# Three attention layers: output projection in fp16 halves, with the rows split by ScalarE and GpSimd before they are turned

## The chip, the cores and the metric

One core of one Trainium2 chip. The metric is the device time of one execution of the whole program in microseconds (us).

## What is computed

Eight blocks in a row over x of 16 sequences, 128 tokens, 256 features: autocorrelation, a quantised FFN, windowed attention (layer 1), a slot FFN, full attention (layer 2), a receptance FFN, rotary attention (layer 3), and a routed FFN. The change touches the three attentions, which all have this shape (keys and values come from a second input; the mask is layer 1's alone):

```python
Q = (query @ Wq.T + bq).reshape(b, s, N_HEADS, HEAD_DIM).transpose(0, 2, 1, 3)
...
scores = jnp.einsum('bhqd,bhkd->bhqk', Q, K) * scale
scores = jnp.where(mask[None, None], scores, jnp.float32(-jnp.inf))
attn = jax.nn.softmax(scores, axis=-1)
out = jnp.einsum('bhqk,bhkd->bhqd', attn, V)
out = out.transpose(0, 2, 1, 3).reshape(b, s, D_MODEL)
return out @ Wo.T + bo
```

Everything is fp32; the result is added to x.

## The kernel before, in words

Each block is a phase with its own tiles and semaphores and a barrier at its end. `attention` (line 629) is built for layers 1, 2 and 3; layers 2 and 3 are "prepared": their keys and values were made earlier and are loaded. Inside a phase the order of the work is written out by hand, one in-order program per engine, and semaphores tie the programs together. A tile n is one sequence: 128 rows, 16 heads.

After a projection part, each engine runs a loop over n with the tiles staggered.

- TensorE (lines 965 to 982), iteration n: `weigh_values(n-2)` (probabilities times values, line 905), `maxima(n+1)` (scores in half precision, line 857; in layer 1 preceded by `add_window`, line 831), `turn_attended(n-3)` (two transposes of the normalised rows, line 920), `turn_sums(n-2)` (line 912), `turn_maxima(n)` (line 863), `output(n-4)` (the output projection, line 927), `scores(n)` (line 876) and `shift(n)` (subtracts the maxima inside PSUM, line 887).
- ScalarE (lines 1071 to 1081), iteration n: `exponentials(n-1, 0)` (line 1027), `sums_out(n-2)` (line 1039), `exponentials(n-1, 1)`, `maxima_out(n)` (line 1021), `attended_out(n-3)` (copies the turned rows out of PSUM, line 1034).
- VectorE (lines 1216 to 1227), iteration n: two `maxima(n+1, pair)` reductions (line 1152), `normalise(n-2)` (a reciprocal, line 1159, and a multiplication that writes `att`, line 1162), `add_output(n-4)` (adds the projection to X, line 1169) and `restate` (statistics, line 101).
- GpSimd: in layers 2 and 3 first eight casts of the queries to half precision (line 1251), each after its query copy (lines 1003, 1006); then for each n `add_bias(n)` (line 1245) and in layer 1 four selects that zero the masked probabilities (line 1266).

Two waits set the stagger: `maxima(n)` on TensorE waits for `prob_ready` at 2(n-2)+1, that is until `exponentials(n-2, 0)` has read its banks (line 849), and `exponentials(n, 0)` waits for `shifted` (line 1024). `turn_maxima(0)` (line 964) stands behind the last query copies (line 962) and the load of the output weights (line 963).

fp16 pairs are used elsewhere in this kernel already: a number is a high fp16 half and a low one, the rest, and `SPLIT = ((0, 0), (0, 1), (1, 0))` (line 43) lists the three products of halves that are summed; weights are scaled by `W_SCALE` (line 37) ahead of it. `Links` (line 59) lets an engine wait for its own last instruction.

Of the kernel before, what the change touches and what calls it, by code (L numbers as in the profile page):

```python
# [25 lines left out]
P = 128  # L26
# [602 lines left out]
def attention(nc, env, layer, windowed=False, rotary=False):  # L629
# [7 lines left out]
    with ExitStack() as ctx:  # L637
# [9 lines left out]
        ident_b = t.sb("ident_b", [P, P], BF16)  # L647
        slot_sel = t.sb("slot_sel", [P, HR, P], BF16)
# [16 lines left out]
        inv_sum = t.sb("inv_sum", [P, HR, R, 1])  # L665
        att = t.sb("att", [P, HR, R, DH])
        attT = t.sb("attT", [P, C, P])
# [4 lines left out]
        ps_a = ps[:, 7].rearrange("p (a n) -> p a n", a=2)  # L672
        ps_max = ps[:, 6].bitcast(BF16).rearrange("p (k i) -> p k i", i=2 * 32)[:, :, 2 * UNREAD:2 * UNREAD + P // H]
# [17 lines left out]
        att_link, att_ready = t.sem("att_link"), t.sem("att_ready")  # L691
# [86 lines left out]
        def _(pe):  # L778
# [112 lines left out]
            def weigh_values(n):  # L891
# [9 lines left out]
                enough(pe, att_ready, n)  # L901
# [13 lines left out]
            def turn_attended(n):  # L915
                pe.wait_ge(att_ready, n + 1)
                enough(pe, attT_ready, n)
                enough(pe, out_added, n - 1)
                for c in range(C):
                    last = pe.transpose(ps_a[:, 0, c * P:(c + 1) * P], att[:, 2 * c:2 * c + 2].rearrange("p j r d -> p (j r d)"), ident[:])  # L920
                last.then_inc(att_turned, 1)

            def output(n):
                pe.wait_ge(attT_ready, n + 1)
                enough(pe, out_added, n)
                for c in range(C):
                    last = pe.matmul(ps_a[:, 1], attT[:, c], wo[:, c], start=c == 0, stop=c == C - 1)
# [35 lines left out]
            pe.wait_ge(w_in[WO], 16)  # L963
# [22 lines left out]
        def _(act):  # L986
# [43 lines left out]
            def attended_out(n):  # L1030
# [3 lines left out]
                act.activation(attT[:], ps_a[:, 0].rearrange("p (c q) -> p c q", c=C), ACT.Copy).then_inc(attT_ready, 1)  # L1034
# [36 lines left out]
            for n in range(1, B + 3):  # L1071
# [8 lines left out]
                if n >= 3:  # L1080
                    attended_out(n - 3)

        @block.vector
        def _(dve):
# [7 lines left out]
            def prepare_rest():  # L1092
# [8 lines left out]
                dve.tensor_copy(ident_b[:], ident[:])  # L1101
                dve.tensor_copy(slot_sel[:], slot_of_row[:].unsqueeze(2).to_broadcast([P, HR, P])).then_inc(made_consts, 1)
# [52 lines left out]
            def normalise(n):  # L1155
                link = Links(dve, att_link, 1, n)
                dve.wait_ge(sums_turned, n + 1)
                dve.wait_ge(maxT_ready, min(n + 3, B))
                link(dve.reciprocal(inv_sum[:], ps_sums[:, :, :, DH:DH + 1]))
                link.done()  # L1160
                enough(dve, att_turned, n)
                dve.tensor_tensor(att[:], ps_sums[:, :, :, 0:DH], inv_sum[:].to_broadcast([P, HR, R, DH]),
                                  ALU.mult).then_inc(att_ready, 1)
# [2215 lines left out]
```

## Time and profile before

| | us |
|---|---|
| runs of the program, median (lowest to highest of 3) | 1998.34 (1996.85 to 2001.65) |
| profiled execution, first to last instruction | 1995.7 |
| TensorE busy in it | 1803.9 |
| VectorE busy | 1473.1 |
| ScalarE busy | 1151.3 |
| GpSimd busy | 427.6 |

The profiled execution's own time stands as its span; the runs also hold what lies around the first and the last instruction. Engines in the rows: PE is TensorE (PEld its weight loads), DVE is VectorE, ACT is ScalarE, POOL is GpSimd, SP issues loads. L927 is line 927. Busy times of consecutive matmuls overlap, since they are pipelined. The output projection's two fp32 matmuls per tile stand in the trace as four instructions.

### The profile page before, as it was taken

How to read it: one execution, taken by the hardware profiler on the slowest of the kernel's cores; microseconds unless marked ns; L12 is line 12 of the kernel's file. 1: busy time of each engine (PE TensorE's matmuls, PEld its weight loads, DVE VectorE, ACT ScalarE, POOL GpSimd, SP SyncE). 2: the span in 40 equal slices, each digit the busy share in tenths (PEclk: the TensorE clock that was granted, in tenths of full speed). 3: DMA queues.
4: the chain of work that ended last, by engine and by line, in shares of the span. 5: the costliest groups of instructions: out<-in, count | busy, mean ns of one | idle time of the engine just before them, and what ended most of it. 6: DMA issues, size and time to landing. Idle time of an engine off the chain costs nothing. (4 is left out here: it accounts for less than half of the span.)

```text
span 1995.7 us, 40905 instructions
## 1 busy us (share of the span) xinstructions
PE 1803.9 (90%) x15928; PEld 1322.2 (66%) x15928; DVE 1473.1 (74%) x3017; ACT 1151.3 (58%) x1946; POOL 427.6 (21%) x484
## 2 busy tenths in 40 slices
PE   7959988897798999999999999997889798699997
PEld 6944456575366666666666777775667376698886
DVE  6986877666777777777777777668666777688885
ACT  3534884655355566666666666553653565387774
POOL 0000500360025422222000000001100210166564
PEclk9979999997899999999999999998999899799999
DMA  6120321002122222222100000004000402678884
GB/s 223 45 89 11 111 101 54 2 3 96 43 96 95 81 77 83 81 79 83 38 22 22 22 1 1 1 1 161 3 23 1 164 3 74 210 239 254 242 255 113
DMA packets 102399, 164.81 MB, mean 83 GB/s; under 512 B 14912, under 2 KB 75392, under 8 KB 101024
## 3 DMA queue, kind: packets, MB, share of 16 engines
q1 hardware_dynamic: 85696, 124.52, 18.4%
q0 software_dynamic: 16512, 37.68, 6.6%
q8 instruction: 128, 2.10, 0.4%
q14 instruction: 63, 0.52, 0.1%
HBM read 126.24 MB, written 38.03 MB: 82 GB/s over the span
## 5 line engine op out<-in xcount | busy, mean ns | idle before, releaser
L2792 PE MATMUL sl_ps_eo<-sl_w,sl_hT 128*128 128x256 f16 x3072 | 353.2, 273 | 0.8 <-DVE sl_hT L3086 0.7
L2769 PE MATMUL sl_ps_h<-sl_slot_inT,sl_w 128*128 128x512 f16 x1536 | 340.6, 380 | 6.6 <-ACT sl_h L2912 6.6
L2792 PEld LDWEIGHTS sl_ps_eo<-sl_w,sl_hT 128*128 128x128 f16 x3072 | 298.6, 98 | 35.8 <-DVE sl_hT L3086 1.3
L2912 ACT ACTIVATE sl_h<-sl_ps_h,sl_b1T 128x512 f32<-128x512 f32 x256 | 175.5, 687 | 178.2 <-PE sl_ps_h L2769 162.4
L2769 PEld LDWEIGHTS sl_ps_h<-sl_slot_inT,sl_w 128*128 128x128 f16 x1536 | 150.3, 98 | 184.4 <-ACT sl_h L2912 9.1
L3086 DVE TENSOR_TENSOR sl_hT<-sl_h,sl_hT 128x512 f16<-128x512 f32 x256 | 180.3, 706 | 94.6 <-ACT sl_hT L2915 90.2
L1152 DVE TENSOR_REDUCE at_neg_max<-at_ps 128x8 bf16<-128x1024 f32 x96 | 113.1, 1219 | 64.0 <-PE at_ps L857 64.0
L2289 PE MATMUL mo_ps_h<-mo_xgT,mo_w 128*128 128x256 f16 x1104 | 126.0, 275 | 2.6 <-issue 1.4
L2300 PE MATMUL mo_ps_eo<-mo_w,mo_hT 128*128 128x256 f16 x1104 | 124.3, 273 | 0.5 <-DVE mo_y L2541 0.5
L1027 ACT ACTIVATE at_probT<-at_ps 128x1024 f32<-128x1024 f32 x96 | 97.8, 1022 | 46.6 <-PE at_ps L887 46.6
L3100 DVE SCALAR_TENSOR_TENSOR sl_result<-sl_ps_eo,sl_b 128x256 f32<-128x256 f32 x128 | 54.3, 424 | 94.9 <-PE sl_ps_eo L2792 91.1
L2289 PEld LDWEIGHTS mo_ps_h<-mo_xgT,mo_w 128*128 128x128 f16 x1104 | 107.5, 99 | 18.6 <-issue 4.6
L1251 POOL CAST at_QT_half<-at_QT 128x1024 f16<-128x1024 f32 x16 | 18.1, 1131 | 459.5 <-ACT at_QT L1006 430.3
L2300 PEld LDWEIGHTS mo_ps_eo<-mo_w,mo_hT 128*128 128x128 f16 x1104 | 107.1, 98 | 12.8 <-issue 0.8
L2409 POOL DMA_INDIRECT out<-mo_y_scaled,mo_to_i x46 | 82.9, 1802 | 97.0 <-DMA out<-mo_y_scaled,mo_to_i 54.1
L2915 ACT ACTIVATE sl_hT<-sl_h 128x512 f16<-128x512 f32 x128 | 80.6, 629 | 4.1
L2891 ACT ACTIVATE sl_combT<-sl_ps_lt 128x512 f32<-128x512 f32 x32 | 19.1, 597 | 110.0 <-PE sl_ps_lt L2748 110.0
L2364 ACT ACTIVATE mo_h<-mo_ps_h,mo_b 128x256 f32<-128x256 f32 x184 | 76.8, 475 | 4.2 <-PE mo_ps_h L2289 2.9
L1704 PE MATMUL qf_ps<-qf_xqT,qf_w_inT 128*128 128x512 f16 x288 | 66.8, 394 | 8.6 <-DVE qf_xqT L1960 6.2
L1245 POOL TENSOR_TENSOR X<-X,at_bo 128x256 f32<-128x256 f32 x48 | 35.0, 730 | 159.9 <-DVE at_neg_max L1152 157.3
L2517 DVE CAST mo_hT<-mo_h 128x512 f16<-128x512 f32 x92 | 39.3, 427 | 38.8 <-ACT mo_h L2364 38.8
L2905 ACT ACTIVATE sl_slot_inT<-sl_ps_in 128x512 f16<-128x512 f32 x64 | 38.1, 597 | 50.6 <-PE sl_ps_in L2757 50.1
(478 smaller groups left out, 3836.5 us busy)
## 6 DMA issues: line engine op xcount, KB each, us to landing
mo_w_raw<-in_L_ffn_W SPq DMA_DIRECT2D x46, 1024.0 KB, 8.5
sl_w_in<-in_L_ffn_w SPq DMA_DIRECT2D x16, 1024.0 KB, 5.3
value_rows<-sl_xn POOLq DMA_DIRECT2D x32, 256.0 KB, 2.3
at_v<-value_rows SPq DMA_DIRECT2D x8, 1024.0 KB, 13.4
sl_xn<-keys POOLq DMA_DIRECT2D x16, 256.0 KB, 3.0
sl_xn<-values POOLq DMA_DIRECT2D x32, 128.0 KB, 2.5
mo_b<-in_L_ffn_b SPq DMA_DIRECT2D x23, 128.0 KB, 4.2
keys<-qf_w_inT SPq DMA_DIRECT2D x10, 256.0 KB, 2.1
```

The lines of the kernel that those rows point to most:

```text
L1027: act.activation(probT[:, n % 2, 2 * pair:2 * pair + 2].rearrange("p r j q -> p r (j q)"), ps[:, at:at + 2], ACT.Exp, scale=SCALE).then_in ...
L1152: dve.tensor_reduce(neg_max[:, n % 2, 2 * pair:2 * pair + 2, 0:HR], ps[:, at:at + 2].rearrange("p r (j k) -> p r j k", j=HR), AX.X, ALU.ma ...
L1704: last = pe.matmul(pair(q)[:, g], w_inT[:, w, i, k, c * P:(c + 1) * P], xqT[:, x, k, tokens], start=(k, a) == (0, 0), stop=(k, a) == (C - ...
L2289: last = pe.matmul(ps_h[:, q % 3, j % 2], w1_of(m, wp)[:, k, j * P:(j + 1) * P], xgT[:, m % 2, xp, k], start=(k, a) == (0, 0), stop=(k, a) ...
L2300: last = pe.matmul(ps_eo[:, s, 0:D], hT[:, m % 2, hp, j, s * P:(s + 1) * P], w2_of(m, wp)[:, j], start=(j, a) == (0, 0), stop=(j, a) == (H ...
L2364: act.activation(h[:, q % 2, j % 2], ps_h[:, q % 3, j % 2], ACT.Relu, bias=b1[:, m % WB, j:j + 1], scale=1.0 / W_SCALE).then_inc(h_ready, 1)
L2409: pool.indirect_dma_start(env.out, bass.IndirectOffsetOnAxis(ap=to_i[:, q:q + 1].bitcast(U32), axis=0), y_scaled[:, m % 2, s], None, compu ...
L2769: last = pe.matmul(ps_h[:, j % 2], w1[:, e % 2, w, k, j * P:(j + 1) * P], slot_inT[:, q % 2, x, k].rearrange("p b s -> p (b s)"), start=(k ...
L2792: last = pe.matmul(ps_eo[:, b % 2, 0:D], hT[:, hp, j, b * P:(b + 1) * P], w2[:, e % 2, w, j], start=(j, a) == (0, 0), stop=(j, a) == (HJ - ...
L2912: act.activation(h[:, j % 2], ps_h[:, j % 2], ACT.Gelu, bias=b1T[:, q // G4, j:j + 1], scale=1.0 / W_SCALE).then_inc(h_ready, 1)
L2915: act.activation(hT[:, 0, j], h[:, j % 2], ACT.Copy).then_inc(h_high, 1)
L3086: dve.tensor_tensor(hT[:, 1, j], h[:, j % 2], hT[:, 0, j], ALU.subtract).then_inc(h_split, 1)
```

## The change

The normalised rows `att` (128 x 256, fp32) are split before they are turned: ScalarE copies them to fp16 (high), GpSimd subtracts (low). TensorE turns both halves with an fp16 identity, four transposes of 128x128 for two, into one PSUM area read as fp16; ScalarE copies out 128x512 fp16 for 128x256 fp32. The output projection does, for each of the two halves c of the features, three products of fp16 halves in place of one fp32 matmul. GpSimd makes the weights' halves once per layer in three instructions, and TensorE waits for these in place of the weights' load. GpSimd's masks of layer 1 move behind the next tile's bias add.

```diff
+        ident_h = t.sb("ident_h", [P, P], F16)
...
+        wo_scaled = t.sb("wo_scaled", [P, C, D])
+        wo_parts = t.sb("wo_parts", [P, 2, C, D], F16)
         att = t.sb("att", [P, HR, R, DH])
-        attT = t.sb("attT", [P, C, P])
+        att_parts = t.sb("att_parts", [P, 2, HR, R, DH], F16)
+        attT = t.sb("attT", [P, 2, C, P], F16)
...
+        ps_attT = ps_a[:, 0].bitcast(F16).rearrange("p (a c q) -> p a c q", a=2, c=C)
...
             def weigh_values(n):
...
-                enough(pe, att_ready, n)
+                enough(pe, att_link, 2 * n)
...
             def turn_attended(n):
                 pe.wait_ge(att_ready, n + 1)
...
-                for c in range(C):
-                    last = pe.transpose(ps_a[:, 0, c * P:(c + 1) * P], att[:, 2 * c:2 * c + 2].rearrange("p j r d -> p (j r d)"), ident[:])
+                for a in range(2):
+                    for c in range(C):
+                        last = pe.transpose(ps_attT[:, a, c], att_parts[:, a, 2 * c:2 * c + 2].rearrange("p j r d -> p (j r d)"), ident_h[:])
...
             def output(n):
...
-                    last = pe.matmul(ps_a[:, 1], attT[:, c], wo[:, c], start=c == 0, stop=c == C - 1)
+                    for i, (x, w) in enumerate(SPLIT):
+                        last = pe.matmul(ps_a[:, 1], attT[:, x, c], wo_parts[:, w, c], start=(c, i) == (0, 0), stop=(c, i) == (C - 1, 2))
...
-            pe.wait_ge(w_in[WO], 16)
+            pe.wait_ge(wo_ready, 1)
             turn_maxima(0)
...
-                act.activation(attT[:], ps_a[:, 0].rearrange("p (c q) -> p c q", c=C), ACT.Copy).then_inc(attT_ready, 1)
+                act.activation(attT[:], ps_attT, ACT.Copy).then_inc(attT_ready, 1)
+
+            def attended_high(n):
+                act.wait_ge(att_link, 2 * (n + 1))
+                enough(act, att_turned, n)
+                act.activation(att_parts[:, 0], att[:], ACT.Copy).then_inc(att_high, 1)
...
                 if n >= 3:
                     attended_out(n - 3)
+                if 2 <= n < B + 2:
+                    attended_high(n - 2)
...
+                dve.tensor_copy(ident_h[:], ident[:])
...
             def normalise(n):
-                link = Links(dve, att_link, 1, n)
+                link = Links(dve, att_link, 2, n)
...
                 link(dve.reciprocal(inv_sum[:], ps_sums[:, :, :, DH:DH + 1]))
+                enough(dve, att_ready, n)
+                link(dve.tensor_tensor(att[:], ps_sums[:, :, :, 0:DH], inv_sum[:].to_broadcast([P, HR, R, DH]), ALU.mult))
                 link.done()
-                enough(dve, att_turned, n)
-                dve.tensor_tensor(att[:], ps_sums[:, :, :, 0:DH], inv_sum[:].to_broadcast([P, HR, R, DH]),
-                                  ALU.mult).then_inc(att_ready, 1)
...
-                dve.tensor_tensor(t.X[:, n], t.X[:, n], ps_a[:, 1], ALU.add).then_inc(out_added, 1)
+                dve.scalar_tensor_tensor(t.X[:, n], ps_a[:, 1], 1.0 / W_SCALE, t.X[:, n], ALU.mult, ALU.add).then_inc(out_added, 1)
...
-            for n in range(B):
-                add_bias(n)
...
+            def output_weights():
+
+                pool.wait_ge(w_in[WO], 16)
+                pool.tensor_scalar(wo_scaled[:], wo[:], W_SCALE, None, ALU.mult).then_inc(wo_link, 1)
+                pool.wait_ge(wo_link, 1)
+                pool.tensor_copy(wo_parts[:, 0], wo_scaled[:]).then_inc(wo_link, 1)
+                pool.wait_ge(wo_link, 2)
+                pool.tensor_tensor(wo_parts[:, 1], wo_scaled[:], wo_parts[:, 0], ALU.subtract).then_inc(wo_ready, 1)
+
+            def attended_low(n):
+                pool.wait_ge(att_high, n + 1)
                 if windowed:
...
+                    pool.wait_ge(masked, min(4 * (n + 2), 4 * B))
+                pool.tensor_tensor(att_parts[:, 1], att[:], att_parts[:, 0], ALU.subtract).then_inc(att_ready, 1)
+
+            def mask(n, pair):
+                pool.wait_ge(bo_added, min(n + 2, B))
+                enough(pool, att_ready, n - 1)
+                pool.wait_ge(prob_ready, 2 * n + pair + 1)
...
+            output_weights()
+            for n in range(B + 2):
+                if n < B:
+                    add_bias(n)
+                if windowed and 1 <= n <= B:
+                    mask(n - 1, 0)
+                    mask(n - 1, 1)
+                if n >= 2:
+                    attended_low(n - 2)
```

`output_weights` stands behind the eight query casts of layers 2 and 3. The body of `mask` is that of the old loop.

## Rows read from the trace of the kernel before

**Rows 1.** The page's first line.

```profile
span 1995.7 us, 40905 instructions
```

**Rows 2.** Stages: window, length, each engine's busy us, clock (1.00 full), DMA, GB/s.

```profile
390.00:445.00 55.00, 53.65 (x1056) 40.93 (x1054) 39.28 (x65) 33.23 (x52) 34.80 (x52) 1.00 0.01 3
1402.00:1407.00 5.00, 4.72 (x73) 4.00 (x72) 2.19 (x2) 1.30 (x2) 0.72 (x1) 0.66 0.01 3
1592.00:1600.00 8.00, 5.67 (x138) 4.55 (x138) 4.71 (x4) 4.81 (x7) 2.18 (x4) 1.00 0.02 3
```

**Rows 3.** Timeline of TensorE, layer 1: start, duration, operation, count, idle before and releaser.

```profile
405.00 1.08 PE L927 MATMUL at_ps<-at_wo,at_attT 128*128 128x256 f32 x4
406.01 1.15 PE L876 MATMUL at_ps<-at_QT,at_KT 32*128 32x256 f32 x16
406.98 0.40 PE L887 MATMUL at_ps<-at_neg_maxT,at_slot_sel 32*128 32x128 bf16 x16
```

**Rows 4.** Timeline of ScalarE, the same iteration: two tiles' first exponentials.

```profile
402.18 1.02 ACT L1027 ACTIVATE at_probT<-at_ps 128x1024 f32<-128x1024 f32 x1 [0.86 <-PE at_ps L887]
...
407.42 1.03 ACT L1027 ACTIVATE at_probT<-at_ps 128x1024 f32<-128x1024 f32 x1 [0.86 <-PE at_ps L887]
```

**Rows 5.** Timeline of VectorE, the same iteration.

```profile
404.36 2.35 DVE L1152 TENSOR_REDUCE at_neg_max<-at_ps 128x8 bf16<-128x1024 f32 x2 [1.48 <-PE at_ps L857]
...
406.91 0.42 DVE L1162 TENSOR_TENSOR at_att<-at_ps,at_inv_sum 128x256 f32<-128x256 f32 x1
```

**Rows 6.** Timelines of ScalarE and VectorE, layer 2, one iteration.

```profile
1434.62 1.02 ACT L1027 ACTIVATE at_probT<-at_ps 128x1024 f32<-128x1024 f32 x1 [0.86 <-PE at_ps L887]
...
1436.24 2.36 DVE L1152 TENSOR_REDUCE at_neg_max<-at_ps 128x8 bf16<-128x1024 f32 x2 [0.94 <-PE at_ps L857]
```

**Rows 7.** Line 1152 in each layer's loop: shortest/median/longest ns, first to last start.

```profile
L1152 DVE TENSOR_REDUCE at_neg_max<-at_ps x25: 1211/1224/1225, 378.4 to 441.1; 128x8 bf16<-128x1024 f32 x25
...
L1152 DVE TENSOR_REDUCE at_neg_max<-at_ps x25: 1211/1224/1225, 1407.6 to 1465.1; 128x8 bf16<-128x1024 f32 x25
...
L1152 DVE TENSOR_REDUCE at_neg_max<-at_ps x25: 1214/1224/1225, 1600.6 to 1658.3; 128x8 bf16<-128x1024 f32 x25
```

**Rows 8.** Chain that ended last, routed FFN: start, us, fp16 matmuls of 128x256.

```profile
1927.97 5.24 PE mo_ps_eo L2300 x48
```

**Rows 9.** Timeline of ScalarE in the slot FFN, two copies in a row.

```profile
488.24 0.41 ACT L2856 ACTIVATE sl_slot_parts<-sl_slot_rows 128x256 f16<-128x256 f32 x1
488.55 0.60 ACT L2862 ACTIVATE sl_slotsT<-sl_ps_h 128x512 f16<-128x512 f16 x1
```

**Rows 10.** Timeline of GpSimd, layer 1: masks and bias add of a tile.

```profile
399.65 1.38 POOL L1266 TENSOR_SCALAR_AFFINE_SELECT at_probT<-at_probT 64x512 f32<-64x512 f32 x2 [0.20 <-ACT at_probT L1027]
401.20 0.73 POOL L1245 TENSOR_TENSOR X<-X,at_bo 128x256 f32<-128x256 f32 x1 [0.17 <-POOL at_probT L1266]
```

**Rows 11.** Timelines of TensorE and GpSimd at the loop's start, layers 2 and 3.

```profile
1397.63 0.23 PE L863 MATMUL at_ps<-at_ident_b,at_neg_max 128*128 128x128 bf16 x1 [0.92 <-ACT at_QT L1006]
...
1397.64 1.04 POOL L1251 CAST at_QT_half<-at_QT 128x1024 f16<-128x1024 f32 x1 [0.30 <-ACT at_QT L1006]
...
1591.00 1.04 POOL L1251 CAST at_QT_half<-at_QT 128x1024 f16<-128x1024 f32 x1 [1.97 <-ACT at_QT L1003]
...
1591.98 0.22 PE L863 MATMUL at_ps<-at_ident_b,at_neg_max 128*128 128x128 bf16 x1 [2.52 <-DVE at_neg_max L1152]
```

**Rows 12.** Lines 2968 and 2991 on GpSimd, slot FFN, as rows 7.

```profile
L2968 POOL CAST sl_xn<-sl_xn x16: 611/616/1488, 586.5 to 738.6; 128x512 f16<-128x512 f32 x16
...
L2991 POOL TENSOR_TENSOR sl_xn<-sl_xn x8: 1270/1328/2126, 585.1 to 679.1; 128x512 f32<-128x512 f32 x8
```

**Rows 13.** Timeline of TensorE at the end of layer 1's loop.

```profile
454.91 1.94 PE L905 MATMUL at_ps<-at_probT,at_v 128*32 128x128 f32 x32 [2.75 <-issue]
```

**Rows 14.** Timeline of TensorE: second weighing of layers 2 and 3.

```profile
1410.84 1.08 PE L905 MATMUL at_ps<-at_probT,at_v 128*32 128x128 f32 x32 [0.50 <-DVE at_att L1162]
...
1603.81 1.24 PE L905 MATMUL at_ps<-at_probT,at_v 128*32 128x128 f32 x32 [0.50 <-DVE at_att L1162]
```

More of the change, by code:

```diff
@@ L690, in attention @@
         pv_made, sumsT_ready, sums_turned = t.sem("pv_made"), t.sem("sumsT_ready"), t.sem("sums_turned")
-        att_link, att_ready = t.sem("att_link"), t.sem("att_ready")
+        att_link, att_high, att_ready = t.sem("att_link"), t.sem("att_high"), t.sem("att_ready")
+        wo_link, wo_ready = t.sem("wo_link"), t.sem("wo_ready")
         att_turned, attT_ready = t.sem("att_turned"), t.sem("attT_ready")
@@ L1243, in add_bias @@
                 if windowed:
-                    enough(pool, masked, 4 * n)
+                    enough(pool, masked, 4 * (n - 1))
                 pool.tensor_tensor(t.X[:, n], t.X[:, n], bo[:], ALU.add).then_inc(bo_added, 1)
@@ L1253, in _ @@
                 pool.wait_ge(ones_made, 2)
-            for n in range(B):
-                add_bias(n)
-                if windowed:
-                    pool.wait_ge(bo_added, n + 1)
-                    for pair in range(2):
-                        pool.wait_ge(prob_ready, 2 * n + pair + 1)
-                        for half in range(2):
-                            rows = slice(P // 2 * half, P // 2 * (half + 1))
-                            far = slice(P // 2 * (1 - half), P // 2 * (2 - half))
-                            heads = probT[rows, n % 2, 2 * pair:2 * pair + 2].rearrange("p r j q -> p (r j) q")[:, :, far]
-                            sign = 1 - 2 * half
-                            enough(pool, masked, 4 * n + 2 * pair + half)
-                            pool.affine_select(heads, heads, pattern=[[0, 2 * HR], [-sign, P // 2]], compare_op=ALU.is_ge, fill=0.0,
-                                               base=0, channel_multiplier=sign).then_inc(masked, 1)
+            def output_weights():
[5 more added lines that the diff above has]
+                pool.tensor_tensor(wo_parts[:, 1], wo_scaled[:], wo_parts[:, 0], ALU.subtract).then_inc(wo_ready, 1)
@@ new lines, in attended_low @@
+            def attended_low(n):
+                pool.wait_ge(att_high, n + 1)
+                if windowed:
+                    pool.wait_ge(masked, min(4 * (n + 2), 4 * B))
[4 more added lines that the diff above has]
+                pool.wait_ge(prob_ready, 2 * n + pair + 1)
+                for half in range(2):
+                    rows = slice(P // 2 * half, P // 2 * (half + 1))
+                    far = slice(P // 2 * (1 - half), P // 2 * (2 - half))
+                    heads = probT[rows, n % 2, 2 * pair:2 * pair + 2].rearrange("p r j q -> p (r j) q")[:, :, far]
+                    sign = 1 - 2 * half
+                    enough(pool, masked, 4 * n + 2 * pair + half)
+                    pool.affine_select(heads, heads, pattern=[[0, 2 * HR], [-sign, P // 2]], compare_op=ALU.is_ge, fill=0.0,
+                                       base=0, channel_multiplier=sign).then_inc(masked, 1)
```

## The prediction

> **What bounds the kernel now.** I looked first at the span [rows 1]: 1995.7 us; the table of busy times gives TensorE nine tenths of it. That share says nothing of the three attention layers that the change touches, so I took the stage view of their tile loops. In layer 1 TensorE is busy for 53.65 of 55 us at full clock [rows 2], which invites the thought that cheaper matmuls shorten the loop one for one. The timelines of one steady iteration [rows 3 to 6] show what closes the circle. ScalarE's first exponential of a tile starts at 402.18; when it is done TensorE may write the maxima of two tiles later into the freed banks, and VectorE's reduction of them starts at 404.36. TensorE then runs transposes, output projection, scores and shift without a hole, the shift ends at 407.38, and the next exponential starts at 407.42. One turn is 5.24 us, and the output projection lies on it. The reader should see a second chain in the same rows: VectorE goes from that reduction to the normalised rows, done at 406.91 + 0.42 = 407.33, only 0.09 us before the same exponential. Nothing joins the two there today.
>
> The loops' lengths come from the reductions' first and last starts [rows 7]: 25 of them, so 12 periods, make 62.7 us in layer 1 (5.23 each), 57.5 in layer 2 (4.79) and 57.7 in layer 3 (4.81).
>
> **The output projection.** Removed are two fp32 matmuls of 128x256 per tile, four instructions in the trace, from 405.00 to 406.01 [rows 3], so 1.01 us. Added are six in fp16; 48 of that shape take 5.24 us [rows 8], so 0.109 each and 0.66 together. TensorE gets back 0.35 us per tile. Two fp32 transposes become four fp16 ones, which I leave at nothing. If the relief set the period, 36 of the shown periods would give back 36 x 0.35 = 12.6 us.
>
> **The copy of the high half.** This is the term that decides. ScalarE is in order, and the new copy stands after the turned rows' copy of iteration n and ahead of the first exponential of tile n. It waits for the normalisation of tile n-2, the VectorE work that ended 0.09 us before that exponential. So the exponential, and through it the maxima matmul and the next reduction, now waits for VectorE. The new circle: exponential start to reduction start, 402.18 to 404.36, 2.18 us [rows 4, 5]; reduction start to normalised rows, 404.36 to 407.33, 2.97; a handover of 0.04, as between shift and exponential [rows 3, 4]; the copy until the next instruction may start, 0.31, from 488.24 to 488.55 for the same 128x256 fp32 to fp16 copy [rows 9]. Together 5.50 us in layer 1. In layers 2 and 3 there is no window matmul, and exponential to reduction is 1434.62 to 1436.24, 1.62 [rows 6], so the circle is 4.94. Over 12 periods: layer 1 12 x (5.50 - 5.23) = 3.3 us, layer 2 12 x (4.94 - 4.79) = 1.8, layer 3 12 x (4.94 - 4.81) = 1.6; the loops lose 6.7 us, though TensorE has less to do. Its own turn is then 5.24 - 0.35 = 4.89 in layer 1, 0.6 under the new circle, so the relief goes into idle time. Bounds: the copy could cost its whole 0.41 [rows 9], 0.10 x 36 = 3.6 us more; or it could be ready early enough to cost nothing, which is the first rival.
>
> **GpSimd's low half and masks.** The subtraction is a 128x256 tensor_tensor; the bias add of that shape takes 0.73 [rows 10]. It starts after the copy (0.04 + 0.41 after the normalised rows) and ends 1.2 us after them. TensorE wants the halves after its next maxima matmul, which starts no sooner than 0.35 + 1.02 (the exponential [rows 4]) = 1.37 after. I cost it at nothing; the exponential hides it, and if it came later the turning would wait, with the 0.6 us of TensorE's slack behind that. In layer 1 each GpSimd turn now has 0.73 add, 4 x 0.69 masks (1.38 for two [rows 10]), 0.73 low and four self-waits of 0.17 [rows 10]: 4.9 of 5.5 us. The masks are late next, with 0.6 us of room per turn before the weighing of the values waits for them.
>
> **Small edits.** The copy of the turned rows has twice the elements and takes 0.60, as 128x512 in fp16 out of PSUM does [rows 9]; ScalarE idles 0.86 us before the exponential [rows 4], which covers what it grows by. The residual add with a scale, the wait on the normalisation and the fp16 identity are VectorE work, and VectorE waits 1.48 us per tile for the maxima [rows 5]. Cost nothing.
>
> **The weights' split.** Three GpSimd instructions of 128x512 per layer, and TensorE waits for the last of them ahead of the first turn of maxima. In layer 1 GpSimd is idle long before, cost nothing. In layers 2 and 3 they queue behind the eighth cast of the queries, which itself waits for the last query copy. Before, TensorE turned the maxima at 1397.63 and 1591.98 while that cast ran until 1398.68 and 1592.04 [rows 11]. The cast of this size takes 0.61 and the tensor_tensor 1.33 [rows 12]. The scaling, which no row shows in this shape, lies between these two; I take the cast, also a one-input operation. So 0.61 + 0.17 + 0.61 + 0.17 + 1.33 = 2.89 us, and 0.17 to hand over: 3.06. TensorE goes on at 1401.74 and 1595.10, later by 4.1 and 3.1 us. Nothing else has work then, so all 7.2 us are on the path. Bounds: the longest of these in the trace are 1.49 and 2.13 [rows 12], up to 2.6 more per layer. VectorE has just finished its reductions there and waits for TensorE, so I take the medians; by the longest the sum would grow by 5 us, part of the third rival. The Trainium skill, GPSIMD Engine Reference, section Key points, says that GpSimd shares its SBUF interfaces with VectorE and contends with its instructions of two SBUF inputs; by that rule the long ones of these rows fell beside such work, and the third rival is what it would do here.
>
> **The clock.** After 2.75 us of waiting at the end of layer 1 32 matmuls took 1.94 us [rows 13] that take 1.08 elsewhere [rows 14]; layer 2's start holds a stretch granted 0.66, a mixture of 1.2 and 2.4 GHz, layer 3's none [rows 2]. From first turn of maxima to the second weighing layer 2 needs 1397.63 to 1410.84, 13.2 us, layer 3 1591.98 to 1603.81, 11.8 [rows 11, 14]: the low level costs 1.4. With TensorE idle for some 5 us I expect it in layer 3 too, plus 1.4; layer 2 pays it already. Bounds 0 and 2.8.
>
> **The tails.** The last outputs of each layer follow one another, so there the 0.35 counts, two or three times, against longer copies and the two new steps before the last turn: about -0.3 us per layer, -1.0 in all; bounds -3 and +2.
>
> **Sum.** 6.7 + 7.2 + 1.4 - 1.0 = +14.3 us: span 1995.7 to 2010.0. The runs' median, 1998.34, lies 2.6 above this span, with what is around it; the forecast is 1998.34 + 14.3 = 2012.6.
>
> **Rivals.** *ScalarE's idle time takes the copy, and TensorE sets the period* (faster). For it: 0.86 us of idle before each exponential and a TensorE without holes. Against it: the copy's input comes 0.09 us before the exponential's. It decides if the normalised rows come 0.6 us earlier than the rows show (407.42 - 0.35 - 0.31 - 0.04 = 406.72 instead of 407.33). Then -12.6 - 1.0 + 7.2 = -6.4, without the clock's term: 1991.9. *The split is hidden* (same): the weights landed early, and if something else held the first turn of maxima as long, only 6.7 - 1.0 = +5.7 would be left: 2004.0; against it, rows 11 show TensorE starting at once. *GpSimd becomes the bound* (slower still): if contention stretched its turn in layer 1 from 4.9 to 5.8 us and the split to its upper end, 12 x 0.3 + 5 = 8.6 more: 2021. That the change does not do as it says would need the fp16 rate to be missed; off the path, that moves nothing.
>
> **How the numbers follow.** Forecast 0.60, copy hidden 0.06, split hidden 0.12, GpSimd the bound 0.14, the rest, of unlisted waits, 0.08. This kernel can be told from no change beyond about 0.3%, 6 us: 1992.3 to 2004.3. Faster 0.05, from the first rival; same 0.13, of it 0.10 from the second, 0.01 from the first and 0.02 from the rest; slower 0.82. The range 2004 to 2021 reaches from the second rival to the third and leaves out the first and some of the rest.
>
> **What would show it.** In the changed profile: loops of about 66, 59 and 59 us over the same 12 periods; ScalarE's exponential following the high copy directly, the copy waiting for VectorE; TensorE with idle time in the loops; a first turn of maxima released by GpSimd 3 to 4 us later in layers 2 and 3; a low clock right after. Wrong would be a loop in which the exponential still waits for the shift, or a GpSimd that is done before the last query copy.

## The result and the profile after

The changed kernel's median is 2017.13 us in 4 runs (2014.95 to 2022.45), against 1999.99 for the kernel before in the same comparison: 17.1 us. The ratio given for it, 1.0119 with the 95% interval [1.0093, 1.0144], is larger than that of these two medians; on 1999.99 it makes 23.8 us. A second comparison with six of its runs gave 1.0109 [1.009, 1.0128], some 22 us on 1995.57, where the medians differ by 23.9. Forecast were 14.3 us. The profiled execution is 25.0 us longer than the one before; it is the slowest of the four.

The page of the changed kernel, the span and three of its groups (busy, mean ns of one | idle time of the engine ahead of it, and what ended most of that):

```profile
span 2020.7 us, 41528 instructions
...
L1168 DVE TENSOR_REDUCE at_neg_max<-at_ps 128x8 bf16<-128x1024 f32 x96 | 113.0, 1219 | 79.4 <-PE at_ps L863 79.4
...
L1035 ACT ACTIVATE at_probT<-at_ps 128x1024 f32<-128x1024 f32 x96 | 97.1, 1015 | 10.6 <-PE at_ps L893 10.6
...
L911 PE MATMUL at_ps<-at_probT,at_v 128*32 128x128 f32 x1536 | 52.2, 276 | 24.0 <-DVE at_att L1177 16.3
```

The exponentials (line 1035) hardly wait for the shift any more: 10.6 us in all. What they wait for now stands ahead of the copy before them. Timeline of ScalarE, layer 1, two neighbouring instructions, which answer to [rows 4]:

```profile
407.35 0.42 ACT L1047 ACTIVATE at_att_parts<-at_att 128x256 f16<-128x256 f32 x1 [0.89 <-DVE at_att L1177]
407.68 1.01 ACT L1035 ACTIVATE at_probT<-at_ps 128x1024 f32<-128x1024 f32 x1
```

Timeline of VectorE there, as [rows 5]:

```profile
404.34 2.35 DVE L1168 TENSOR_REDUCE at_neg_max<-at_ps 128x8 bf16<-128x1024 f32 x2 [1.60 <-PE at_ps L863]
...
406.89 0.43 DVE L1177 TENSOR_TENSOR at_att<-at_ps,at_inv_sum 128x256 f32<-128x256 f32 x1
```

The reader should see the foretold circle: 404.34 to 407.32 on VectorE, 0.03 to hand over, 0.33 of copy, and the exponential at 407.68, with no idle time ahead of it. The reductions' first and last starts in the three loops, as [rows 7]:

```profile
L1168 DVE TENSOR_REDUCE at_neg_max<-at_ps x25: 1212/1223/1225, 382.2 to 448.3; 128x8 bf16<-128x1024 f32 x25
...
L1168 DVE TENSOR_REDUCE at_neg_max<-at_ps x25: 1211/1223/1226, 1417.4 to 1476.7; 128x8 bf16<-128x1024 f32 x25
...
L1168 DVE TENSOR_REDUCE at_neg_max<-at_ps x25: 1214/1223/1225, 1618.6 to 1678.1; 128x8 bf16<-128x1024 f32 x25
```

12 periods take 66.1, 59.4 and 59.5 us, 7.0 more than before in all.

The start of layer 2, as [rows 11]: timeline of GpSimd after the eighth cast.

```profile
1401.59 1.04 POOL L1266 CAST at_QT_half<-at_QT 128x1024 f16<-128x1024 f32 x1 [0.30 <-ACT at_QT L1014]
1402.61 1.51 POOL L1273 TENSOR_SCALAR at_wo_scaled<-at_wo 128x512 f32<-128x512 f32 x1
1404.19 0.60 POOL L1275 CAST at_wo_parts<-at_wo_scaled 128x512 f16<-128x512 f32 x1
1404.88 1.15 POOL L1277 TENSOR_TENSOR at_wo_parts<-at_wo_scaled,at_wo_parts 128x512 f16<-128x512 f32 x1
```

Timeline of TensorE, the first turns of maxima and first scores of layers 2 and 3:

```profile
1406.13 0.26 PE L869 MATMUL at_ps<-at_ident_b,at_neg_max 128*128 128x128 bf16 x1 [5.46 <-issue]
...
1407.23 2.05 PE L882 MATMUL at_ps<-at_QT,at_KT 32*128 32x256 f32 x16
...
1607.19 0.27 PE L869 MATMUL at_ps<-at_ident_b,at_neg_max 128*128 128x128 bf16 x1 [6.06 <-POOL at_wo_parts L1277]
...
1608.30 2.05 PE L882 MATMUL at_ps<-at_QT,at_KT 32*128 32x256 f32 x16
```

TensorE starts 0.10 us after the split ends (1406.13 against 1404.88 + 1.15), and then works slowly: these scores take 2.05 us, in steady iterations 1.15 [rows 3]. The stages behind the two turns (columns as in [rows 2]) were granted 0.50 to 0.59 of the full clock, the lower of the two levels or nearly so, and here layer 3 has it too:

```profile
1406.00:1411.00 5.00, 3.20 (x54) 2.41 (x58) 2.36 (x2) 2.81 (x4) 1.43 (x3) 0.50 0.02 3
1411.00:1416.00 5.00, 5.00 (x73) 4.06 (x76) 2.35 (x2) 1.23 (x3) 0.72 (x1) 0.59 0.00 0
1607.00:1612.00 5.00, 3.13 (x53) 2.33 (x54) 2.36 (x2) 2.74 (x4) 1.49 (x3) 0.50 0.00 0
1612.00:1616.00 4.00, 4.00 (x37) 3.35 (x41) 2.35 (x2) 1.03 (x2) 0.72 (x1) 0.50 0.01 4
```

So that all kernels can be compared by piece (the experiments below explain their names), each layer is cut at instructions of its timelines: *wait* is from the start of tile 0's first reduction to the first turn of maxima, *start* from there to the first reduction of tile 3, *loop* the 12 periods to the first reduction of tile 15, *tail* from there to the end of the last output. *Rest* is the span less all these (and less 13.0 us of wait and start in layer 1, the same in all).

| one profile of each | span | loops 1, 2, 3 | waits 2, 3 | starts 2, 3 | tails 1, 2, 3 | rest |
|---|---|---|---|---|---|---|
| before | 1995.7 | 62.7, 57.5, 57.7 | 4.23, 2.49 | 9.97, 8.59 | 25.9, 20.5, 20.5 | 1712.6 |
| after | 2020.7 | 66.1, 59.4, 59.5 | 8.78, 6.02 | 11.23, 11.40 | 23.8, 20.9, 20.9 | 1719.6 |
| after again | 2019.6 | 66.1, 59.4, 59.5 | 8.77, 6.02 | 12.04, 9.65 | 25.4, 20.7, 21.2 | 1717.7 |
| late wait | 2005.5 | 66.1, 59.4, 59.4 | 4.23, 2.49 | 8.61, 8.59 | 25.4, 23.3, 21.3 | 1713.7 |
| copy alone | 1999.9 | 66.0, 59.3, 59.3 | 4.24, 2.49 | 8.60, 10.49 | 26.0, 20.5, 20.5 | 1709.6 |
| copy behind | 2015.3 | 62.7, 57.5, 57.7 | 8.77, 6.02 | 11.17, 11.29 | 25.3, 23.5, 23.5 | 1714.7 |
| copy behind, late wait | 2000.6 | 62.8, 57.6, 57.5 | 4.23, 2.49 | 9.96, 10.49 | 24.4, 21.6, 22.9 | 1713.6 |
| unscaled | 2013.9 | 66.1, 59.4, 59.6 | 7.86, 5.13 | 9.59, 10.99 | 25.4, 20.7, 21.3 | 1714.7 |
| hold | 2007.0 | 66.1, 59.4, 59.4 | 8.77, 6.02 | 10.50, 9.95 | 25.4, 21.2, 20.7 | 1706.5 |
| relief | 1985.0 | 61.5, 57.0, 56.7 | 4.23, 2.49 | 8.61, 10.58 | 23.0, 20.1, 19.7 | 1708.1 |
| between | 1994.2 | 59.5, 52.8, 52.8 | 8.78, 6.02 | 10.78, 11.32 | 22.7, 20.6, 22.7 | 1713.1 |
| between, late wait | 1981.8 | 59.5, 52.8, 52.8 | 4.23, 2.49 | 8.61, 10.50 | 22.7, 22.7, 21.6 | 1710.8 |
| before with between | 1988.0 | 62.4, 55.8, 55.8 | 4.23, 2.48 | 8.60, 9.95 | 22.9, 20.3, 20.2 | 1712.4 |
| relief with between | 1975.5 | 59.8, 53.1, 53.1 | 4.23, 2.49 | 8.60, 9.88 | 21.9, 19.2, 19.2 | 1710.9 |

Loops and waits repeat to some tenths from profile to profile; starts and tails do so to 2 us, and the rest, whose code is the same in all, to 13 us. Of the 25.0 us, loops are 7.0, waits 8.1, starts 4.1, tails -1.2, and 7.0 lie in that rest.

### The profile page after: what moved, and what is told of

The parts are those of the page before. It is cut to its first block and busy times, and to the rows that moved or that the text cites. A ratio compares the mean times of both kernels' runs of the same rounds, so it can differ in the third digit from the quotient of the medians.

```text
span 2020.7 us, 41528 instructions
## 1 busy us (share of the span) xinstructions
PE 1801.9 (89%) x16120; PEld 1325.4 (66%) x16120; DVE 1478.0 (73%) x3020; ACT 1174.6 (58%) x1994; POOL 463.2 (23%) x541
## 3 DMA queue, kind: packets, MB, share of 16 engines
q8 instruction: 130, 2.13, 0.4%
## 5 line engine op out<-in xcount | busy, mean ns | idle before, releaser
L1035 ACT ACTIVATE at_probT<-at_ps 128x1024 f32<-128x1024 f32 x96 | 97.1, 1015 | 10.6 <-PE at_ps L893 10.6
L911 PE MATMUL at_ps<-at_probT,at_v 128*32 128x128 f32 x1536 | 52.2, 276 | 24.0 <-DVE at_att L1177 16.3
## 6 DMA issues: line engine op xcount, KB each, us to landing
at_v<-value_rows SPq DMA_DIRECT2D x8, 1024.0 KB, 13.1
```

The costliest lines, as they stand in the source:

```text
L1035: act.activation(probT[:, n % 2, 2 * pair:2 * pair + 2].rearrange("p r j q -> p r (j q)"), ps[:, at:at + 2], ACT.Exp, scale=SCALE).then_in ...
```

## The experiments

Theory: three things cost, namely the copy in the circle, the weights' split in front of the first turn, and the low clock that TensorE's wait brings with it.

**The changed kernel again** (no edit).

> The changed kernel once more, beside the three that follow. Theory (sum by stages): the three attention layers took 21.5 us more in the first profile (starts of the loops 8.7 for the wait on the weights' split and 4.1 for what follows it at a low clock, loops 7.1, the rest of the layers 1.6), and the 3.5 us in the other blocks were chance; so 19 to 22 us more than the kernel before, ratio 1.010 to 1.011, and a second profile shows the same attention stages but other differences in the other blocks. Rival: the 4.4 us that the routed FFN took more belong to the change, since its first matmuls ran at a low clock; then this profile shows them again, and the ratio is 1.012 or more.

2019.42 us, ratio 1.0109 [1.009, 1.0128]: a little nearer to no change than the first comparison, but 22 us, not 14. The rival is half met: the ratio stays under its 1.012, but the routed FFN, from TensorE's first to last matmul, took 302.6 us before, 307.4 in the first profile and now 310.1. Over the profiles of the table it takes 302.6 to 304.9 in the three with the fp32 projection and 304.1 to 310.1 in the others; its granted clock is 0.96 where it takes 304.1 and 0.93 where it takes 310.1. Whether the change has a part in that, or chance alone, these profiles do not settle.

**Late wait.** The wait for the weights' halves stands where they are used:

```diff
-            pe.wait_ge(wo_ready, 1)
             turn_maxima(0)
...
             def output(n):
+                if n == 0:
+                    pe.wait_ge(wo_ready, 1)
```

> The wait of TensorE for the weights' halves moves from ahead of the first turn of maxima to ahead of the first output projection, four iterations later; nothing else differs. Theory: the wait was the whole of the loss at the loops' starts, with the low clock that followed it, so this kernel is 12 to 13 us faster than the changed one and 7 to 9 us slower than the kernel before (1.004), its loops still 66 us in layer 1 and 59.5 in layers 2 and 3 over 12 periods. Rival: something else holds the first turn of maxima nearly as long (the queue of casts on GpSimd, the query copies), so that at most 4 us come back.

2006.34 us, 1.0046 [1.003, 1.0062], so 13.1 under the changed kernel. The waits are back at 4.23 and 2.49. Timeline of TensorE, first turn and first scores of layer 2:

```profile
1398.12 0.23 PE L869 MATMUL at_ps<-at_ident_b,at_neg_max 128*128 128x128 bf16 x1 [0.92 <-ACT at_QT L1015]
...
1399.03 1.10 PE L882 MATMUL at_ps<-at_QT,at_KT 32*128 32x256 f32 x16
```

The scores take 1.10 again. The two stretches behind each of the two first turns:

```profile
1398.00:1403.00 5.00, 2.90 (x72) 2.44 (x73) 3.03 (x3) 3.57 (x5) 4.71 (x5) 1.00 0.01 3
1403.00:1407.00 4.00, 3.41 (x87) 2.63 (x86) 1.96 (x3) 2.16 (x4) 1.67 (x3) 1.00 0.00 0
1596.00:1601.00 5.00, 2.23 (x66) 1.78 (x67) 3.02 (x4) 3.50 (x4) 4.85 (x6) 1.00 0.00 0
1601.00:1606.00 5.00, 4.41 (x94) 3.56 (x94) 2.96 (x3) 2.50 (x4) 1.32 (x2) 1.00 0.01 3
```

The clock stays at its upper level while GpSimd casts and splits, busy for 4.71 and 4.85 us of each layer's first stretch; 8.1 us of waits went away, and with them 5.4 of starts against the first profile of the changed kernel, 4.5 against the second. In the times the wait's price is 13.1 us here, for 8.6 foretold; two more kernels below lose the same wait and give back 14.9 and 8.8, so 12 us on the mean of the three.

How much of it is the clock is less sure than the 8.1 of waiting, since the low level comes without this wait, too: the kernel before has 0.66 in layer 2's start [rows 2]. By the table, the two starts together take 20.6 to 22.6 us in the five profiles with the wait (21.9 on the mean; *hold* left aside) and 17.2 to 20.5 in the eight without it (18.8): 3 us.

**Unscaled.** The first of the three split instructions becomes a plain copy; the weights' scaling and its inverse are left out.

```diff
-                dve.scalar_tensor_tensor(t.X[:, n], ps_a[:, 1], 1.0 / W_SCALE, t.X[:, n], ALU.mult, ALU.add).then_inc(out_added, 1)
+                dve.scalar_tensor_tensor(t.X[:, n], ps_a[:, 1], 1.0, t.X[:, n], ALU.mult, ALU.add).then_inc(out_added, 1)
...
-                pool.tensor_scalar(wo_scaled[:], wo[:], W_SCALE, None, ALU.mult).then_inc(wo_link, 1)
+                pool.tensor_copy(wo_scaled[:], wo[:]).then_inc(wo_link, 1)
```

> The changed kernel with the weights' scaling as a plain copy on GpSimd in place of the multiplication by a constant, and the residual add with a factor of one (the scaling of the weights is left out). Theory: the multiplication costs 1.5 us on GpSimd where a copy of that size costs 0.6, so TensorE's first turn of maxima comes 0.9 us earlier in layers 2 and 3, about 2 us less in all. Rival: 1.5 us is what the first of the three instructions takes whatever it is (it waits for the weights' load or for its own start), and the copy takes 1.5 as well.

2018.58 us, 1.0112 [1.0071, 1.0153]; times that spread from 2006.09 to 2022.20 decide nothing about 2 us, the profile does. Timeline of GpSimd, layer 2:

```profile
1400.90 0.62 POOL L1273 COPY at_wo_scaled<-at_wo 128x512 f32<-128x512 f32 x1
1401.59 0.62 POOL L1275 CAST at_wo_parts<-at_wo_scaled 128x512 f16<-128x512 f32 x1
1402.29 1.15 POOL L1277 TENSOR_TENSOR at_wo_parts<-at_wo_scaled,at_wo_parts 128x512 f16<-128x512 f32 x1
```

0.62 us in the same place for 1.51, and both waits shorter by 0.9. The long first instruction is the multiplication's own price; that the first of a row takes long whatever it is, is ruled out.

**Hold.** TensorE's clock-holding matmuls ahead of its wait, 3 or 10 of them, become 18 and 20 more in layers 2 and 3:

```diff
-            hold_clock(pe, env, ps[:, 0, 0:P], 10 if rotary else 3)
+            hold_clock(pe, env, ps[:, 0, 0:P], 30 if rotary else 21 if prepared else 3)
```

> The changed kernel with 18 and 20 more of the matmuls that keep TensorE busy, ahead of the wait for the weights' halves in layers 2 and 3. Theory: the clock falls because TensorE stands idle there; held busy it stays at full clock, the first turn of maxima comes when it did (the split on GpSimd sets it), and from there to the third tile's reduction layers 2 and 3 take 8.6 us each instead of 11.2 and 11.4: 5 us less than the changed kernel. Rival: the 4.1 us after the wait come from GpSimd's late bias adds or the halves themselves, and stay.

2010.4 us, 1.0095 [1.006, 1.013]: not told apart from the changed kernel. The waits are the same 8.77 and 6.02, but most of TensorE's idle time in them is gone; ahead of the two first turns some is left:

```profile
1398.58 0.22 PE L869 MATMUL at_ps<-at_ident_b,at_neg_max 128*128 128x128 bf16 x1 [1.44 <-issue]
...
1598.80 0.22 PE L869 MATMUL at_ps<-at_ident_b,at_neg_max 128*128 128x128 bf16 x1 [1.59 <-issue]
```

The stages behind the first turns, two of layer 2 and two of layer 3:

```profile
1398.00:1403.00 5.00, 2.75 (x54) 2.10 (x58) 2.36 (x2) 2.81 (x4) 1.88 (x3) 0.67 0.02 3
1403.00:1408.00 5.00, 5.00 (x81) 4.12 (x84) 2.36 (x2) 1.51 (x3) 0.72 (x1) 0.64 0.00 0
1598.00:1603.00 5.00, 2.23 (x66) 1.78 (x67) 2.37 (x3) 3.50 (x4) 2.02 (x3) 1.00 0.02 3
1603.00:1608.00 5.00, 4.72 (x69) 4.05 (x73) 2.35 (x2) 1.30 (x3) 0.81 (x2) 0.66 0.01 3
```

Each layer's first stretch has a higher granted clock than in the changed kernel (0.67 and 1.00 for 0.50), but the second ones, at 0.64 and 0.66, still hold the low level. The starts are 10.50 and 9.95, where the changed kernel had 11.23 and 11.40, then 12.04 and 9.65. The mechanism that I assumed, that matmuls ahead of the wait keep the clock through the start, fell in this form; what a start without the last 1.44 and 1.59 us of idle time would do was not tried.

**Copy alone.** The kernel before, and ScalarE copies the rows to a tile that nothing reads, in the place of the new copy; VectorE's next multiplication waits for that copy.

```diff
                 if n >= 3:
                     attended_out(n - 3)
+                if 2 <= n < B + 2:
+                    attended_high(n - 2)
...
+                enough(dve, att_high, n)
```

> The kernel before with one thing added: ScalarE's copy of the normalised rows to fp16, at the place where the change has it, into a tile that nothing reads; the output projection is fp32 as before. Theory: the place of this copy alone closes the circle through VectorE, so the loops take what they take in the changed kernel, 66 us in layer 1 and 59 to 59.5 in layers 2 and 3 over 12 periods, 6 to 7 us slower in all (1.0033). Rival: ScalarE's 0.86 us of idle time takes the copy, and the loops stay at 62.7, 57.5 and 57.7.

2002.33 us, 1.0049 [1.0027, 1.0071]. The loops are 66.0, 59.3 and 59.3: with the fp32 projection the same as with the fp16 one. The copy alone makes the period, as the prediction had it. In the times it costs 9.1 us by the medians, for 6.6 of longer loops; the ratio's interval reaches from 5 to 14.

**Copy behind.** ScalarE's copy and GpSimd's low half move behind the next tile's first exponential, and TensorE turns the halves after its output; the wait at the start stays.

```diff
                 if n <= B:
                     exponentials(n - 1, 0)
+                if n >= 3:
+                    attended_high(n - 3)
...
                 if n >= 4:
                     output(n - 4)
+                if 3 <= n < B + 3:
+                    turn_attended(n - 3)
...
```

> The copy of the high half moves behind the first exponential of the next tile on ScalarE, the low half behind the first pair of masks on GpSimd, and TensorE turns the halves after the output projection instead of before it; the wait for the weights' halves stays. Theory: the copy ahead of the exponential made the circle of 5.50 and 4.95 us; without it TensorE sets the period, 4.9 us in layer 1 (59 us over 12 periods, 4 less than in the kernel before) and 4.8 in layers 2 and 3 (57.5, as in the kernel before). So 10 to 11 us faster than the changed kernel, and 9 to 12 us slower than the kernel before. Rival: GpSimd's low half or the longer copy of the turned rows made the loops longer; then the periods stay at 5.4 to 5.5 and 4.9.

2017.0 us, 1.0102 [1.0082, 1.0121]: a miss. The loops lost their 7 us, but no more; 62.7, 57.5 and 57.7 are those of before, and the relief of TensorE did not show. Five of the seven went into the tails of layers 2 and 3, 23.5 each for some 21. Timeline of TensorE at layer 3's end:

```profile
1689.51 1.44 PE L935 MATMUL at_ps<-at_wo_parts,at_attT 128*128 128x256 f16 x6 [1.41 <-DVE X L1184]
1690.74 0.63 PE L927 MATMUL at_ps<-at_ident_h,at_att_parts 128*128 128x128 f16 x4
...
1692.67 1.44 PE L935 MATMUL at_ps<-at_wo_parts,at_attT 128*128 128x256 f16 x6 [1.29 <-DVE X L1184]
```

The last turning stands behind the last output but one, which waits for VectorE's addition: one step more in a row, at a clock at which six matmuls take 1.44 instead of 0.82. How much of the longer tails is that step and how much the clock is not shown: the late wait has 23.3 in layer 2 without it.

**Copy behind and late wait together.**

> The two edits of the runs before together. Theory: both losses go, and what is left is TensorE's relief in layer 1's loop: 2 to 5 us faster than the kernel before (0.998), loops of 59, 57.5 and 57.5 us. Rival: the two edits do not add up, because a loop that starts earlier waits for the halves at the first output, and the kernel ends 2 us or more slower than the kernel before.

2002.14 us, 1.0031 [1.0016, 1.0046]: a miss too. 4.2 us under the late wait alone, 14.9 under the copy behind with the wait, and still slower than before.

**Relief.** The fp16 projection without a copy in the circle: TensorE turns the fp32 rows as before, and ScalarE's copy out of PSUM gives the high half. The rows' low half is left out of the result, and the third product takes the high half again; the wait is late.

```diff
-                pe.wait_ge(att_ready, n + 1)
+                pe.wait_ge(att_link, 2 * (n + 1))
...
-                        last = pe.matmul(ps_a[:, 1], attT[:, x, c], wo_parts[:, w, c], start=(c, i) == (0, 0), stop=(c, i) == (C - 1, 2))
+                        last = pe.matmul(ps_a[:, 1], attT[:, 0, c], wo_parts[:, w, c], start=(c, i) == (0, 0), stop=(c, i) == (C - 1, 2))
...
-                if 2 <= n < B + 2:
-                    attended_high(n - 2)
...
-                if n >= 2:
-                    attended_low(n - 2)
```

> The output projection in six fp16 matmuls alone: the normalised rows are turned in fp32 as before, ScalarE copies the turned rows to fp16 once, the product that wants the low half reads the high half again, and no row is split (the low half of the rows is left out of the result); the weights' halves are waited for at the first output. Theory: in layer 1 TensorE's turn sets the period, so its loop falls from 62.7 by up to 12 x 0.35 = 4.2 us; in layers 2 and 3 the chain through VectorE's normalisation and the weighing holds at 4.70 per tile, so these fall by at most 1.3 each: 4 to 7 us faster than the kernel before. Rival: the relief is spread over idle time everywhere, and the loops stay within 1 us.

1995.84 us, 1.0013 [1.0, 1.0027]; a miss in the times. The loops are 1.2, 0.5 and 1.0 us shorter than before, 2.7 in all, where 0.35 per tile would have made 12.6. What stops them? TensorE's timeline of the kernel *before* has a wait that the prediction left out, though [rows 14] show it; here are one iteration of layer 1 and one of layer 2:

```profile
407.44 1.08 PE L905 MATMUL at_ps<-at_probT,at_v 128*32 128x128 f32 x32
...
1434.78 1.08 PE L905 MATMUL at_ps<-at_probT,at_v 128*32 128x128 f32 x32 [0.19 <-DVE at_att L1162]
```

The weighing of the values (line 905) waits for the normalised rows of the tile before it, since both use one PSUM area. For layers 2 and 3 the expectation above counted on it, for layer 1 it did not. In layer 1 before, the weighing started 0.11 us after the rows (407.44 against 407.33 [rows 5]); over 12 periods that is 1.3 us, about all that the relief could win there. In the relief's own layer 1 it starts 0.09 us after them, and TensorE is idle until then:

```profile
402.92 0.43 DVE L1175 TENSOR_TENSOR at_att<-at_ps,at_inv_sum 128x256 f32<-128x256 f32 x1
...
403.44 1.08 PE L911 MATMUL at_ps<-at_probT,at_v 128*32 128x128 f32 x32 [0.32 <-issue]
```

Hence a new theory: whatever the projection costs, the date of the normalised rows sets a floor, in layer 1 through the copy 5.50 us, without it 5.11 by my sum (the relief's loop of 61.5 us makes 5.13).

**Between.** VectorE normalises between the two reductions, not after both; the wait at the start stays.

```diff
                 if n + 1 < B:
                     maxima(n + 1, 0)
-                    maxima(n + 1, 1)
                 if 2 <= n < B + 2:
                     normalise(n - 2)
+                if n + 1 < B:
+                    maxima(n + 1, 1)
```

> VectorE normalises tile n-2 between the two reductions of tile n+1 in place of after both; all else is the changed kernel. Theory (in the loops only the date of the normalised rows binds: through the high copy ahead of the exponential, 5.50 us per turn in layer 1, and without the copy through the weighing, which waits for the same rows, 5.11 us): the rows come 1.1 us earlier, both circles open, and TensorE sets the period by its own parts, 1.14 + 0.55 + 0.34 + 0.23 + 0.45 + 0.05 + 0.76 + 0.96 + 0.46 = 4.94 us in layer 1 and some 4.50 in layers 2 and 3: 12 periods of 59.3, 54 and 54 us, together 17 to 18 less than the changed kernel's 185. Time about 17 us under it, ratio to the kernel before 1.002 to 1.004. Rival (the second reduction, 0.7 us later, or GpSimd with 4.5 us of work per turn in layer 1, takes over as the bound): layer 1 stays at 62 us or more.

1997.83 us, 1.0017 [1.0, 1.0035]. The loops are 59.5, 52.8 and 52.8, 20 less than in the changed kernel. Timeline of VectorE, one iteration of layer 1:

```profile
405.93 1.23 DVE L1168 TENSOR_REDUCE at_neg_max<-at_ps 128x8 bf16<-128x1024 f32 x1 [1.00 <-PE at_ps L863]
407.12 0.26 DVE L1175 RECIPROCAL at_inv_sum<-at_ps 128x16 f32<-128x16 f32 x1
407.41 0.42 DVE L1177 TENSOR_TENSOR at_att<-at_ps,at_inv_sum 128x256 f32<-128x256 f32 x1
407.87 1.22 DVE L1168 TENSOR_REDUCE at_neg_max<-at_ps 128x8 bf16<-128x1024 f32 x1
```

ScalarE, the same place one iteration earlier:

```profile
402.99 0.41 ACT L1047 ACTIVATE at_att_parts<-at_att 128x256 f16<-128x256 f32 x1
403.75 1.02 ACT L1035 ACTIVATE at_probT<-at_ps 128x1024 f32<-128x1024 f32 x1 [0.35 <-PE at_ps L893]
```

And TensorE:

```profile
403.30 0.41 PE L893 MATMUL at_ps<-at_neg_maxT,at_slot_sel 32*128 32x128 bf16 x16
403.64 1.08 PE L911 MATMUL at_ps<-at_probT,at_v 128*32 128x128 f32 x32
404.92 0.62 PE L837 MATMUL at_ps<-at_window_b,at_ident_b 64*64 64x256 bf16 x8 [0.20 <-ACT at_probT L1035]
...
406.54 0.82 PE L935 MATMUL at_ps<-at_wo_parts,at_attT 128*128 128x256 f16 x6
407.30 1.15 PE L882 MATMUL at_ps<-at_QT,at_KT 32*128 32x256 f32 x16
408.26 0.41 PE L893 MATMUL at_ps<-at_neg_maxT,at_slot_sel 32*128 32x128 bf16 x16
```

The copy follows another ScalarE instruction at once, the exponential waits for the shift again, and the turn is 4.96 us (403.30 to 408.26) with one hole of 0.20. The circle is open, and GpSimd did not become the bound: in layer 1 it still idles 0.51 us ahead of a low half.

**Between and late wait.**

> As the run with the normalisation between the reductions, and TensorE waits for the weights' halves ahead of the first output instead of ahead of the first turn of maxima. Theory: the loops' 17 us and the start's 8 us are both won back; 12 periods of 59.3, 54 and 54 us against 62.7, 57.5 and 57.7 before, about 10 us less, of which a few may go to a lower clock at starts and tails: ratio 0.995 to 0.998, the first version faster than the kernel before. Rival (what the loops win is given back by the clock, as it was in the run where the copy stood behind the exponential): ratio 0.999 to 1.002.

1989.01 us, 0.9965 [0.9945, 0.9985]: faster than both kernels, as expected. Here the wait's removal gives 8.8 us, little more than the waits themselves.

**The kernel before with the same swap.**

> The kernel before with the normalisation between the two reductions, and nothing of the change. Theory (before, TensorE has no hole in its turn of 5.23 us, so earlier rows win nothing): loops 62.7, 57.5 and 57.7 us within 0.5, ratio 0.999 to 1.001. Rival (VectorE's chain held the period before, too): loops shorter by 1 us or more each, ratio under 0.998, and then what the last run wins would not be the fp16 projection's.

1989.89 us, 0.9978 [0.9965, 0.9992]. Here the rival was half right: layer 1 keeps its 62.4, but layers 2 and 3 lose 1.75 and 1.95 us. There the wait for the rows held the period before, not TensorE's own work alone.

**Relief with the same swap** (the result leaves out what relief does).

> The fp16 projection alone (rows turned in fp32 and copied out of PSUM as their high half only; the low half is left out of the result, and the product that would take it takes the high half again), with the normalisation between the reductions. Theory: without copy, low half and split in the loops, TensorE's turn is again the period: 59.6, 54 and 54 us, about 8 less than the 175.1 of the same kernel with both reductions first, as short as with the split, since that is hidden. Rival (the earlier rows do not open the circle): 61.5, 57.0 and 56.7 as there.

1983.55 us, 0.9948 [0.9927, 0.9969]; 59.8, 53.1 and 53.1: the loops of the full split to 0.3 us, so copy and low half are hidden once the rows come early.

The last four tell what the fp16 projection is worth. With early rows in both, it shortens the loops by 62.4 - 59.5, 55.8 - 52.8 and 55.8 - 52.8, together 8.8 us (0.24 per turn). The tails give back 3.6 (67.0 for 63.4). Without the split they are shorter, 60.3 in the relief with the swap, and 62.8 in the relief against the late wait's 70.0: in these profiles the split costs some 7 us in the tails. The spans differ by 6.2, but the medians by 0.9 only, and the two ratios overlap: that fp16 makes this kernel faster at all is not shown. The spans are those of single runs, with fp16 of one at 1983.53, well under its median, without it of one at 1989.70, at its median. Which term takes the rest is open. Its runs follow their mean granted clock, from 1980.21 us at 0.963 to 1993.85 at 0.954, while those of the swap without fp16 had 0.959 to 0.966; where in these runs the clock fell is not known.

## Why the prediction was right or wrong

The forecast of 14.3 us was too small: 17.1 and 23.9 by the two pairs of medians. The mechanism held, the loops' term too; what failed is the term of the clock, and less so the split's. One reading failed beside them without a price in the sum.

- *The circle through the copy*: right, by the step and by the size. 5.50 us per period were foretold for layer 1 and 5.50 measured; the three loops lost 7.0 us for 6.7 foretold, and the copy alone does the same (6.6).
- *"Nothing joins the two there today"*: wrong. The weighing waits for the normalised rows already; [rows 14] named them as its releaser. The sum survived, since the copy's circle was the longer one, but the relief of "36 x 0.35 = 12.6" and the first rival's 1991.9 did not stand: without the copy, the relief wins 2.7 us. And the 0.35 itself is 0.24 where the rows come early.
- *The first rival's condition*, rows that come 0.6 us earlier, is what the swap fulfils; TensorE's own turn was put at 4.89 and is 4.96.
- *The weights' split*: the step is right, the term too small. The scaling, placed "between these two" prices of 0.61 and 1.33 and taken at the lower, took 1.51, above both. The trace before has a row that bounds it from above: GpSimd's TENSOR_SCALAR of 128x2048 at line 1653 took 1.90. It gives no size, since four times the elements take only 1.26 times as long. The subtraction was cheaper, 1.15 for 1.33, and the gaps 0.08 for 0.17. The waits grew by 4.55 and 3.53 for 4.1 and 3.1.
- *The clock*: the step that failed, in "layer 2 pays it already". With the longer wait it pays more: layer 2's start grew by 1.3 us and layer 3's by 2.8, in the second profile 2.1 and 1.1; 3.1 to 4.1 us for 1.4, above the upper bound of 2.8. Removing the wait gave 13.1, 14.9 and 8.8 us back, 12.3 on the mean, for 7.2 + 1.4 foretold. With the 9.1 of the copy alone, for which 6.7 were foretold, these make 21.4 us, near the 22 of the second comparison; where the copy's time beyond its 6.6 in the loops lies is not shown.
- *GpSimd as the bound*: did not happen. Its turn in layer 1 has 4.5 us of work, not 4.9, and even a 4.96 us period leaves room. The low half takes 0.67 us (median 677 ns of 48), beside VectorE's work or not. The Trainium skill, GPSIMD Engine Reference, section Key points, warns of contention with VectorE's instructions of two SBUF inputs. The low halves do not test that, since beside them VectorE ran its statistics, which read one tile, or took one of its two operands from PSUM. The rows on which the third rival rested agree with it in part: the two casts of 1.49 us and the 2.13 [rows 12] did run beside a VectorE instruction on two SBUF tiles (1.95 us, line 3038), and line 1653 took 3.82 instead of 1.92 beside another (3.35 us, line 1970); but casts beside a third (line 3105) kept 0.61. The long scaling is no such case: it ran while VectorE stood idle, 0.00 us busy from 1402 to 1407.
- *The tails*: -1.2 and +0.4 in the two profiles for -1.0; the term is within their scatter.
- What remains, 5 to 7 us of the profiles' difference, lies in blocks with the same code. It is within the 13 us by which that piece differs among all the profiles, and 4.8 and 7.5 us of difference are the routed FFN's; how much of it comes from the change was not settled.

The median, 2017.13, lies within the range of 2004 to 2021 as it stands. On the 1998.34 that the forecast starts from, however, the first ratio makes 2022.1, just above the range, and the second 2020.1. The upper end was there for a GpSimd that becomes the bound and for the split's longest prices. GpSimd did not become it, and of these prices only the scaling's came; that the time lies near this end is owed to the clock's term and to what is not settled, so that it lies in the range by the median is in part luck.

## What to carry to other kernels

When a new instruction reads the output of one engine and stands ahead of the critical work of another, look up when that output is made, not how long the instruction takes: 0.33 us of copy cost 0.27 per turn in layer 1 with ScalarE idle 0.86. Before counting a relief, look for every wait that ends within some tenths of the one that binds, also those that the views show as nearly no idle time; here the better edit was to make the rows earlier, two moved lines. And put a wait where its data are used: a wait at a start costs its own length and, here, slow work behind it: 8.8 to 14.9 us in the times, of which the waits themselves are 8.1.

## What the runs showed of the hardware

GpSimd multiplies 128x512 fp32 by a constant in 1.49 to 1.51 us in layers 2 and 3 (1.53 to 1.68 in layer 1), and copies the same in 0.61 to 0.62 in the same place; the fp16 cast takes 0.60 to 0.62. After 5.5 and 6.1 us of idle TensorE, nine to ten us of work at 0.50 to 0.59 of its clock followed, though it was busy throughout the second stretch of each layer (5.00 us of 5.00, 4.00 of 4.00); with matmuls put ahead of the wait and 1.44 and 1.59 us of idle time left, the low level still came in the second stretch. It is not bound to the long wait alone: the kernel before was granted 0.66 from 1402 to 1407 [rows 2].
